# VectorE's order within each slot of a two-recurrence scan, laid out anew

**Profile.** How to read it: one execution, slowest core, us unless ns; L and a number is a source line. 1 busy time by engine, 2 the same in 40 slices (tenths; PEclk the granted TensorE clock), 3 DMA queues, 4 the chain that set the end, 5 groups by cost and what they waited for, 6 DMA issues and landing times.

```text
span 752.2 us, 41925 instructions; the slowest of 8 cores (747.4 to 752.2 us)
## 1 busy us (share of the span) xinstructions
PE 608.8 (81%) x15947; PEld 526.6 (70%) x15947; DVE 588.6 (78%) x3793; ACT 294.4 (39%) x1638; POOL 365.9 (49%) x1557
## 2 busy tenths in 40 slices
PE   5766895578989889888888889999998888988733
PEld 1333474467888788787787888888888877887621
DVE  3887675888888888887787788877777888887645
ACT  2333512334645335534343344443334433433221
POOL 2344257555555555555555555545545555552030
PEclk9655755555555555555555555555555555555555
DMA  7920000000000000000000000000000000000000
GB/s 184 303 76 2 1 1 1 3 3 5 5 4 5 4 4 5 4 5 4 4 5 5 4 4 4 5 3 5 4 5 5 4 5 4 4 3 12 2 1 7
DMA packets 5038, 13.48 MB, mean 18 GB/s; under 512 B 1116, under 2 KB 2468, under 8 KB 4708
## 3 DMA queue, kind: packets, MB, share of 16 engines
q1 hardware_dynamic: 4836, 10.80, 5.0%
HBM read 10.53 MB, written 0.26 MB: 14 GB/s over the span
## 4 chain that ended last, share of the span: by engine, by line
DVE 37%; PE 30%; issue 9%; ACT 5%; POOL 1%; DVEq 1%; POOLq 0%
PE s_ps L1291 12%; PE s_ps L1310 7%; DVE r_rec L1509 7%; DVE r_rec L1501 5%; DVE r_rec L1493 5%; DVE r_th_mid L1487 4%; ACT r_th L1186 4%; PE s_ps L1380 2%; DVE r_rec L1520 2%; DVE c_e L1554 2%; DVE r_rec L1513 2%; PE s_ps L1930 2%; PE s_ps L1281 1%; PE s_ps L1419 1%; DVE c_n_in L1544 1%
## 5 line engine op out<-in xcount | busy, mean ns | idle before, releaser
L1291 PE MATMUL s_ps<-r_th,w_c_mid 128*128 128x2 bf16 x2048 | 178.1, 171 | 64.0 <-ACT r_th L1186 62.2
L1186 ACT ACTIVATE r_th<-r_rec 128x4 f32<-128x4 f32 x512 | 105.9, 207 | 267.9 <-DVE r_rec L1509 259.4
L1291 PEld LDWEIGHTS s_ps<-r_th,w_c_mid 128*128 128x128 bf16 x2048 | 136.7, 105 | 92.8 <-ACT r_th L1186 88.7
L1291 PE MATMUL s_ps<-r_th,w_c_hi 128*128 128x2 bf16 x2048 | 166.9, 165 | 0.0
L1129 POOL TENSOR_TENSOR r_scaled<-r_coef,r_rec 128x8 f32<-128x8 f32 x512 | 104.0, 203 | 108.9 <-DVE r_rec L1501 96.9
L1310 PE MATMUL s_ps<-hidden,w_hh_hi 128*128 128x2 bf16 x1536 | 145.6, 165 | 3.0 <-DVE hidden L1526 2.9
L1142 POOL TENSOR_TENSOR r_rec<-r_scaled,r_rec 128x8 f32<-128x8 f32 x512 | 108.4, 212 | 75.9 <-DVE r_rec L1509 27.0
L1310 PE MATMUL s_ps<-hidden,w_hh_mid 128*128 128x2 bf16 x1536 | 145.3, 165 | 0.0
L1291 PEld LDWEIGHTS s_ps<-r_th,w_c_hi 128*128 128x128 bf16 x2048 | 142.4, 108 | 0.2
L1310 PE MATMUL s_ps<-c_h_mid,w_hh_hi 128*128 128x2 bf16 x1536 | 134.6, 165 | 0.0
L1291 PE MATMUL s_ps<-r_th_mid,w_c_hi 128*128 128x2 bf16 x2048 | 126.8, 166 | 1.4 <-DVE r_th_mid L1487 0.8
(11 more groups left out here) (336 smaller groups left out, 1575.3 us busy)
## 6 DMA issues: line engine op xcount, KB each, us to landing
l_w<-in_w_gate_up SPq DMA_DIRECT2D x1, 1408.0 KB, 20.2
g_w_f<-in_gate_w SPq DMA_DIRECT2D x1, 768.0 KB, 8.6
g_w_f<-in_up_w SPq DMA_DIRECT2D x1, 768.0 KB, 10.2
g_w_f<-in_down_w SPq DMA_DIRECT2D x1, 768.0 KB, 12.2
g_ih<-in_w_ih SPq DMA_DIRECT2D x1, 768.0 KB, 13.2
c_w<-in_w_hh SPq DMA_DIRECT2D x1, 768.0 KB, 15.3
l_qkv<-in_w_qkv SPq DMA_DIRECT2D x1, 768.0 KB, 22.1
l_w<-in_w_down SPq DMA_DIRECT2D x1, 704.0 KB, 21.6
```

What stands on the lines that cost most here:

```text
L1186: nc.scalar.activation(th[:], q, ACT.Tanh).then_inc(tanh_ready, 1)
L1291: return nc.tensor.matmul(out[:, n * B:(n + 1) * B], w[:, m, n * P:(n + 1) * P], x[:, m], start=False, stop=True, skip_group_check=True)
```

**Starting point.**

| what | before |
| --- | --- |
| median of 3 runs | 751.95 us (751.88 to 752.92) |
| profiled execution, slowest of 8 cores | 752.2 us span (747.4 to 752.2) |
| busy: PE / VectorE / ScalarE / GpSimd | 608.8 / 588.6 / 294.4 / 365.9 us |
| chain that ended last, by engine | VectorE 37%, PE 30%, issue 9%, ScalarE 5%, GpSimd 1%, VectorE's queue 1% |
| state (L1509) | 512 times, 162 ns each; 37.2 us of idle time before it, 13.7 of that ended by PE's L1291 |
| sums (L1501) | 512 times, 167 ns each; 21.1 us of idle time before it |
| granted TensorE clock, mean of the core | 0.526 |

**Computes.**

```python
def _derivative(q, p, drive, coupling, bias):
    i_couple = jnp.tanh(q) @ coupling.T
    dq = q - q ** 3 / 3.0 - p + drive + i_couple + bias
    dp = EPSILON * (q + ALPHA - BETA * p)
    return (dq, dp)
...
q_next = jnp.clip(q_next, -CLAMP, CLAMP)      # after four stages
p_next = jnp.clip(p_next, -CLAMP, CLAMP)
...
gate = jax.nn.silu(_quantized_matmul(x, gate_w, gate_scale))
up = _quantized_matmul(x, up_w, up_scale)
... _quantized_matmul(gate * up, down_w, down_scale)
...
def cell(h, x):
    gi = x @ W_ih + b_ih
    gh = h @ W_hh + b_hh
    r = jax.nn.sigmoid(i_r + h_r)
    z = jax.nn.sigmoid(i_z + h_z)
    n = jnp.tanh(i_n + r * h_n)
    h_new = (1.0 - z) * n + z * h
    return (h_new, h_new)
```

**Patch.** The state's two waits change places except in a step's first slot, and so do some other pairs of waits. The reset and the difference of the cell, and the rest of h, come after the cubic term and no longer before it. The clip of h moves from GpSimd to VectorE, behind the sums of the fourth slot. Two feed-forward operations move from the end of a slot to its beginning. The slots open to wide operations and to weights are listed anew.

```diff
-    tight, tight_for_wide = (0,), (0, 2)
+    tight = {at for at in range(4 * TILE) if at % 4 == 0}
+    tight_for_wide = tight | {3, 6, 10}
...
-        return engine == "dve" and slot % 4 in (tight_for_wide if name[0] in wide else tight)
+        return engine == "dve" and slot % (4 * TILE) in (tight_for_wide if name[0] in wide else tight)
...
-        LAST_FROM = 2 * FLOAT8_SLOTS // 4
+        LAST_FROM = (2 * FLOAT8_SLOTS // 4 + TILE - 1) // TILE * TILE
+        WEIGHT_SLOTS = (1, 2, 5, 7, 9, 11, 13, 15)
...                                     # GpSimd, osc(t, i)
-                pool.wait_ge(scaled_ready, 4 * t + i + 1)
                 if i == 0:
+                    pool.wait_ge(scaled_ready, 4 * t + 1)
...
                 else:
-                    pool.wait_ge(state_ready, 4 * t + i)
                     if i == 3:
                         pool.wait_ge(third_ready, t + 1)
+                    pool.wait_ge(state_ready, 4 * t + i)
+                    pool.wait_ge(scaled_ready, 4 * t + i + 1)
...
-                if i == 3:
-                    pool.wait_ge(sum_ready, 4 * t + 4)
-                    TS(rec[:, row(t + 1), q_at(0) + 1, :], ...).then_inc(h_clipped, 1)
...                                     # VectorE
             def state(t, i):
-                dve.wait_ge(sum_ready, 4 * t + i + 1)
+                if i == 0:
+                    dve.wait_ge(sum_ready, 4 * t + i + 1)
                 dve.wait_ge(field_ready, 4 * t + i + 1)
+                if i > 0:
+                    dve.wait_ge(sum_ready, 4 * t + i + 1)
...
+            def clipped_h(t):
+                dve.wait_ge(sum_ready, 4 * t + 4)
+                TS(rec[:, row(t + 1), q_at(0) + 1, :], rec[:, row(t), LAST + 1, :], KAPPA * (CLAMP + SHIFT),
+                   -KAPPA * (CLAMP - SHIFT), ALU.min, ALU.max).then_inc(h_clipped, 1)
...
             def third(t):
+                dve.wait_ge(state_ready, 4 * t + 2)
                 dve.wait_ge(run_third_ready, t + 1)
-                dve.wait_ge(state_ready, 4 * t + 2)
...
             def update(t):
+                dve.wait_ge(t_z_ready, t + 1)
                 dve.wait_ge(diff_ready, t + 1)
-                dve.wait_ge(t_z_ready, t + 1)
...
-            FUSED_AT = 6
-            GATED = {2: gate_scaled, 4: up_scaled, 5: gated_silu, 8: down_scaled, 9: new_x, 10: x_rest}
+            EARLY = {3: gate_scaled, 6: fused, 10: x_rest}
+            LATE = {4: up_scaled, 5: gated_silu, 8: down_scaled, 9: new_x}
...
             def before(t, i):
                 if i == 0 and t > 0:
                     new_hidden(t - 1)
+
+            def between(t, i):
+                if i == 0:
+                    hidden_rest(t)
                 elif i == 2:
                     reset(t)
                 elif i == 3:
                     difference(t)
...                                     # the slot
+                    tiles_at(now, i, EARLY)
                     if t >= 0:
                         before(t, i)
                     if now < S:
                         if i == 2:
                             third(now)
                         tanh_rest(now, i)
-                    if t >= 0 and i == 0:
-                        hidden_rest(t)
+                        cubic(now, i)
+                    if t >= 0:
+                        between(t, i)
                     if now < S:
-                        cubic(now, i)
                         sums(now, i)
+                        if i == 3:
+                            clipped_h(now)
                     if t >= 0:
                         after(t, i)
...
+                    tiles_at(now, i, LATE)
                     if now < S:
                         state(now, i)
```

More of the change, by code:

```diff
@@ L1151, in osc @@
                     TS(run_third[:], run[:], 1.0 / 3, None, ALU.mult).then_inc(run_third_ready, 1)
-                if i == 3:
-                    pool.wait_ge(sum_ready, 4 * t + 4)
-                    TS(rec[:, row(t + 1), q_at(0) + 1, :], rec[:, row(t), LAST + 1, :], KAPPA * (CLAMP + SHIFT),
-                       -KAPPA * (CLAMP - SHIFT), ALU.min, ALU.max).then_inc(h_clipped, 1)
             def cell(t, i):
@@ L1276, in fill @@
                 at = group * FILL_STEPS % DRIVE_STEPS * 4 * W
-                pe.wait_ge(drive_ready, 4 * (group * FILL_STEPS // DRIVE_STEPS) + 4)
                 if group > 0:
                     pe.wait_ge(state_ready, 4 * FILL_STEPS * group)
+                pe.wait_ge(drive_ready, 4 * (group * FILL_STEPS // DRIVE_STEPS) + 4)
                 for n, d in enumerate((drive_hi, drive_mid, drive_lo)):
@@ L1645, in last_weights, with tiles_at @@
                 ins.then_inc(weights_done, 1)
-            FUSED_AT = 6
-            GATED = {2: gate_scaled, 4: up_scaled, 5: gated_silu, 8: down_scaled, 9: new_x, 10: x_rest}
+            EARLY = {3: gate_scaled, 6: fused, 10: x_rest}
+            LATE = {4: up_scaled, 5: gated_silu, 8: down_scaled, 9: new_x}
+            def tiles_at(now, i, jobs):
+                for tile in range(TILES):
+                    at = 4 * (now - (tile + 1) * TILE) + i
+                    if at in jobs:
+                        jobs[at](tile)
             def before(t, i):
@@ L1677, in _ @@
                             float8_weights(4 * now + i)
[L1678 to L1683, removed]
+                        elif now >= LAST_FROM and (4 * now + i) % (4 * TILE) in WEIGHT_SLOTS:
+                            last_weights(len(WEIGHT_SLOTS) * (now // TILE - LAST_FROM // TILE)
+                                         + WEIGHT_SLOTS.index((4 * now + i) % (4 * TILE)))
+                    tiles_at(now, i, EARLY)
                     if t >= 0:
```

**Outcome.** New time over old: 0.9951, so close to no change.

The kernel after takes 748.58 us (median of 4 runs, 747.98 to 748.93); beside it the kernel before took 752.32 us (751.88 to 752.92, four runs, one more than in the table of before). The ratio is 0.9951, with a 95% interval from 0.9939 to 0.9962: half a per cent faster, 3.7 us.

A forecast was written before the change was run, and what follows sets the result against it. In the scan, order on VectorE was taken to decide some slots and TensorE's bursts the others. Gains of 6, 6 and 4 us less losses of 8 and 4 gave about 4 us gained: 748 us, between 738 and 760.

The forecast's parts named there:

- The exchange: Before VectorE's state, where the field comes last: 0.04 us less in about 150 of 384 slots, a gain of 6 us.
- The separate wait where the sum comes last: Before VectorE's state: the sum's wait becomes the separate one, 0.04 us in about 100 slots, a loss of 4 us.
- The h clip on VectorE: Fourth slot, between finished sum and state: 0.06 us later in up to 128 slots, a loss of 8 us.
- The new order of the cell, feed-forward and wide operations: Difference and reset leave the place before tanh's rest, about 6 us gained; two feed-forward operations move into tanh's shadow, 4 us.

**Why the prediction was right in its total and wrong in its terms.**

The prediction said 748 us and the kernel took 748.58. Its gain of 4 us was worked out as 16 us gained less 12 us lost; measured, it is about 10 us gained by one term and 6 to 7 us lost by another, and the rest of the change together is nothing that can be measured. That the totals agree to 1 us is luck: the gains came out some 6 us smaller than predicted, and so did the losses.

**The main cause.** The gain comes from the order of the two waits before VectorE's state. Exchanged alone in the kernel before, they took it from 752.89 to 742.46 us (ratio 0.9865, 0.985 to 0.988); put back into the kernel after, they took it to 759.11 us. With the sum's wait written first, the field's wait was a separate instruction in the queue, and in 362 of the 384 second to fourth slots the state started 0.11 us after the field's matmuls. With the field's wait first the state starts a median of 0.06 us after them in the second and third slots, and with the clip of h on GpSimd in the fourth too. It is 0.06 and not less because the sum's wait is now the separate one: in 223 of 256 second and third slots the state starts 0.10 us after the end of the sum, which ends a median of 0.04 us before the field; only in 25 slots does it follow the field, 0.04 us behind it.

**The exchange, predicted 6 us.** The prediction counted 0.04 us in each of 150 slots in which the field comes last. The mechanism was right and the price near; the count was the mis-sized term: in the trace before the state follows the field in 362 of 384 slots. Exchanged alone, the waits gave 13.8 us over the three slots, 0.036 us a slot. It did not all stay: with GpSimd still clipping h, the first slot became 3.7 us longer, because a shorter fourth slot leaves GpSimd less time and the sum of the first slot waits for its terms (it starts 0.10 us after them in 122 of 127 first slots).

**The separate wait where the sum comes last, predicted as a loss of 4 us.** This was looked for in the wrong slots. The sum ends last mostly in first slots (111 of 128, against 31 of the 384 others), and there the change keeps the old order; that could have been read from the trace before. But the sum's wait, now the separate one, decides the state's start in most second and third slots, where the field ends last by only 0.04 us. It holds the state there 0.02 us longer than the field would (0.06 us behind the matmuls and not 0.04), which in 223 slots is an estimated 5 us. It is contained in the exchange's measured 10 us, and no run measured it by itself.

**The h clip on VectorE, predicted as a loss of 8 us.** Its place was right: it follows the finished sum and stands ahead of the state. In one fourth slot of the kernel after, the sum started at 500.43, the clip at 500.63, the state at 500.81, 0.38 us after the sum's start where 0.37 was predicted; the fourth slots take 144.2 us where they take 129.5 with the clip on GpSimd. What the prediction left out is that the first slot gets 7.0 us back, since GpSimd's terms come earlier. The net was measured by giving the clip back to GpSimd in the kernel after: 742.20 us instead of 749.2 (the kernel after on the scale of those runs), so the move costs 7.0 us; with the sum's wait first in every state it costs 6.0 (759.11 us with the clip on VectorE, 753.12 with it on GpSimd). The predicted 8 was close because two errors met: 0.06 us a slot was reckoned against a fourth slot with the old order of waits (there it is 9.0 us over 128 slots, 0.07), and is half of what the clip takes against one with exchanged waits (14.7 us, 0.11); and the 7.0 us returned were not seen.

**The new order of the cell, feed-forward and wide operations, predicted as gains of 6 and 4 us.** This step failed. The prediction let the reset and the difference leave the place before the rest of tanh and counted the time that they had there, some 0.075 us in each of 80 slots, as time off the loop; beside that it counted 0.07 us for each of two feed-forward operations in 32 tiles. With that order and the smaller exchanges of waits alone, the kernel took 753.12 us, ratio 1.0003 (0.9993 to 1.0012). The rest of tanh does start sooner after tanh (a mean of 0.053 us and not 0.075 in the third slot, 0.040 and not 0.055 in the fourth). Over 128 steps that is 4.7 us, not far from the 6 predicted; but little of it reached the state. After tanh, the field's matmuls end 0.008 us sooner in the third slot and 0.007 in the fourth, and in the third the state starts a mean of 0.012 us later behind them. So the fourth slots became 1.0 us shorter in all and the third 0.5 us longer. In the third slot the sum starts 0.047 us after the cubic's end and not 0.039, with the reset now between them; that this is what ate the third slot's gain was not tested. The reading that failed took the time that an operation had on one stretch of the chain for time that the loop gets back when the operation moves.

**What stays open.** The clip placed on VectorE behind the state was not tried, so how much of the fourth slot's loss is its place and how much the added operation isn't separated. The parts of the new order were not run one by one. And the sum has two waits too, the cubic's first and that of GpSimd's terms second; where the terms decide, as in first slots with the clip on GpSimd, exchanging these was not tried.

**What to carry to other kernels.**

Where an instruction waits for two engines, look which of the two comes last, slot by slot, before counting what an exchange is worth: here the wait that ends last belongs first in the source, and it was a different one in the first slot than in the other three. The gain is bounded by how much later it ends than the other one, since the other one's wait becomes the separate one: here the field ended 0.04 us after the sum, and the exchange took 0.04 to 0.05 us off the distance and not the whole 0.07 us between a separate wait and one that isn't. An operation that needs the result just computed costs most when it is put between that result and the next link of the loop; moving it there from an idle engine pays only if that engine was holding another link by more (here the move took 14.7 us from the fourth slots and gave 7.0 back in the first). A gain read from one stretch of the chain is not a gain per slot: count in how many slots that link is the last, and follow what moved to the end of the loop.

**What the runs showed of the hardware that was not expected.**

Two waits written before one VectorE instruction don't cost the same. Where the event of the second one decides, the instruction starts 0.10 to 0.11 us after it (0.105 to 0.110 us after the field in 362 of 384 slots before, 0.102 to 0.106 us after the sum in 223 of 256 slots after); where that of the first decides, 0.03 to 0.04 us after it (0.035 to 0.040 us after the field in 25 of those 256 slots; 0.033 to 0.037 us after the sum in 98 of 128 first slots with the state's waits exchanged alone). One order against the other is worth 1.4% of the whole kernel here. The Trainium skill, "Perfetto Trace Analysis", section "Identifying Dependency Chains", says that additional waits may stand in instructions ahead of the one that needs them; the traces agree, and add that in this kernel the wait written first is the one that leaves no row of its own, while the one written second does (L1508 before, L1506 with the waits put back).
